# Causal attention with the values two steps behind, ScalarE's share of the linear attention's quotients, and the output stored by chunk

## What was changed

In the causal attention the values of step st - 2 are multiplied in step st, between its first and its second own scores; before, those of step st - 1 behind the fourth. In the full attentions nothing moves. In the linear attention ScalarE adds the epsilon, the quotients of four tiles are taken one tile later, and the sums have two buffers. The second feed-forward block stores X in four chunks, each once its additions are made.

```diff
@@ -1080,7 +1080,11 @@
                     if 0 <= st < n_steps:
                         first = own.pop(0) if own else None
                         second = own.pop(0) if own else None
...
                         pe_scores(pe, st, 0)
+                        if causal and st >= 2:
+                            pe_values(pe, st - 2)
                         if first is not None:
                             pe_unit(pe, first, (1,))
                         pe_scores(pe, st, 1)
@@ -1092,9 +1096,11 @@
                             pe_unit(pe, second, (0,))
-                        if st:
+                        if not causal and st:
                             pe_values(pe, st - 1)
                     elif st == n_steps:
+                        if causal:
+                            pe_values(pe, st - 2)
                         pe_values(pe, st - 1)
@@ -1174,6 +1180,12 @@
                 sp.wait_ge(s["stored"], 16 * SLOT_TILES)
+                if tag == "second":
+                    for c in range(CHUNKS):
+                        sp.wait_ge(s["acc"], 2 * CHUNKS + c + 1)
+                        sp.dma_start(out[0, CHUNK * c:CHUNK * c + CHUNK, :].rearrange("(t p) d -> p t d", p=P),
+                                     X[:, CHUNK * c:CHUNK * c + CHUNK].rearrange("p (t d) -> p t d", d=D)).then_inc(s_out, 16)
+                    sp.wait_ge(s_out, 16 * CHUNKS)
 
@@ -1321,7 +1333,8 @@
                                                    op0=ALU.mult, op1=ALU.add)
-                ins.then_inc(s["acc"], 1)
+                    if t % CT == CT - 1:
+                        ins.then_inc(s["acc"], 1)
 
@@ -1466,7 +1479,7 @@
         s = phase_sems("linear", ("st", "mv", "ve", "rstd", "xh", "turned", "kept", "projected", "v", "relu", "tok", "made", "kv", "c",
-                                  "prod", "red", "den", "o", "qt", "qts", "sum", "own", "state", "oe"))
+                                  "prod", "red", "den", "o", "qt", "qts", "sum", "own", "eps", "rden", "state", "oe"))
         W, B = LW, LB
@@ -1481,8 +1494,9 @@
         BLOCK = arena(11056, N1)
+        EPS = arena(11200, 1)
         PROD = arena(4096, N)
-        RED = arena(16768, CT * N1)
+        RED = [arena(16768 + CT * N1 * i, CT * N1) for i in range(2)]
         TB = [bank(0), bank(1)]
@@ -1507,10 +1521,11 @@
                 pool.memset(BLOCK, 1.0).then_inc(s["made"], 1)
+                pool.memset(EPS, 1e-6).then_inc(s["made"], 1)
                 pool.wait_ge(s["made"], 1)
...
                                    pattern=[[-DH, H], [0, E1]], channel_multiplier=1).then_inc(s["made"], 1)
-                pool.wait_ge(s["made"], 2)
+                pool.wait_ge(s["made"], 3)
                 pool.affine_select(out=BLOCK, in_=BLOCK, compare_op=ALU.is_ge, fill=0.0, base=DH - 1,
@@ -1524,7 +1539,7 @@
                     if t == 0:
-                        pool.wait_ge(s["made"], 3)
+                        pool.wait_ge(s["made"], 4)
                         pool.tensor_tensor(STATE[0], OWN[0], BLOCK, ALU.mult).then_inc(s["state"], 1)
@@ -1578,24 +1593,21 @@
                     dve.wait_ge(s["prod"], t + 1)
-                    if t and t % CT == 0:
-                        dve.wait_ge(s["o"], t // CT)
-                    dve.tensor_reduce(RED[:, N1 * (t % CT):N1 * (t % CT) + N1], PROD.rearrange("p (n d) -> p n d", d=DH), AX.X,
+                    if t >= 2 * CT and t % CT == 0:
+                        dve.wait_ge(s["o"], t // CT - 1)
+                    dve.tensor_reduce(RED[t // CT % 2][:, N1 * (t % CT):N1 * (t % CT) + N1], PROD.rearrange("p (n d) -> p n d", d=DH), AX.X,
                                       ALU.add).then_inc(s["red"], 1)
...
                 def other_tiles(t):
-                    red = RED[:, N1 * (t % CT):N1 * (t % CT) + N1]
+                    red = RED[t // CT % 2][:, N1 * (t % CT):N1 * (t % CT) + N1]
                     dve.wait_ge(s["red"], t + 1)
...
                 def quotients(c):
-                    red = RED.rearrange("p (n e) -> p n e", e=E1)
-                    done = CT * (c + 1) - 1 + 2 * c
-                    dve.wait_ge(s["den"], done)
-                    dve.tensor_scalar(DEN, red[:, :, DH], 1e-6, None, ALU.add).then_inc(s["den"], 1)
-                    dve.wait_ge(s["den"], done + 1)
-                    dve.reciprocal(RDEN, DEN).then_inc(s["den"], 1)
-                    dve.wait_ge(s["den"], done + 2)
+                    red = RED[c % 2].rearrange("p (n e) -> p n e", e=E1)
+                    dve.wait_ge(s["eps"], c + 1)
+                    dve.reciprocal(RDEN, DEN).then_inc(s["rden"], 1)
+                    dve.wait_ge(s["rden"], c + 1)
                     dve.tensor_tensor(XH[:, CHUNK * c:CHUNK * c + CHUNK].rearrange("p (n d) -> p n d", d=DH), red[:, :, 0:DH],
@@ -1608,9 +1620,10 @@
                         other_tiles(t)
-                    if t % CT == CT - 1:
-                        quotients(t // CT)
-                dve.wait_ge(s["made"], 4)
+                    if t and t % CT == 0:
+                        quotients(t // CT - 1)
+                quotients(CHUNKS - 1)
+                dve.wait_ge(s["made"], 5)
                 for c in range(CHUNKS):
@@ -1658,7 +1671,7 @@
                     else:
-                        pe.wait_ge(s["den"], t - 2 + 2 * ((t - 2) // CT))
+                        pe.wait_ge(s["den"], t - 2)
                     for a, b in parts:
@@ -1736,6 +1749,15 @@
 
+                def denominators(c):
+                    act.wait_ge(s["den"], CT * (c + 1) - 1)
+                    if c == 0:
+                        act.wait_ge(s["made"], 4)
+                    else:
+                        act.wait_ge(s["rden"], c)
+                    den = RED[c % 2].rearrange("p (n e) -> p n e", e=E1)[:, :, DH]
+                    act.activation(DEN, den, ACT.Identity, bias=EPS).then_inc(s["eps"], 1)
@@ -1744,6 +1766,8 @@
                             sum_kept(t)
+                    if t % CT == CT - 1:
+                        denominators(t // CT)
                 for c in range(CHUNKS):
@@ -1754,17 +1778,12 @@
 
+    s_out = sem("output_stored")
     attention(True)
...
 
-    s_out = sem("output_stored")
-    with nc.Block() as block:
-        @block.sync
-        def _(sp):
-            sp.dma_start(out.rearrange("b (t p) d -> p (b t) d", p=P), X[:, :].rearrange("p (t d) -> p t d", d=D)).then_inc(s_out, 16)
-            sp.wait_ge(s_out, 16)
     top.close()
```

## What the kernel has to compute

```python
# causal attention
attn = jnp.einsum('bhqd,bhkd->bhqk', Q, K) * SCALE
attn = jnp.where(causal, attn, -jnp.inf)
attn = jax.nn.softmax(attn, axis=-1)
out = jnp.einsum('bhqk,bhkd->bhqd', attn, V)
...
# linear attention
kv_cumsum = jnp.cumsum(jnp.einsum('bhld,bhle->bhlde', k_prime, v), axis=2)
context = jnp.einsum('bhld,bhlde->bhle', q_prime, kv_cumsum)
norm = jnp.einsum('bhld,bhld->bhl', q_prime, jnp.cumsum(k_prime, axis=2))
output = context / (norm[..., None] + EPS)
...
# feed-forward block: full softmax attention, then one of 8 experts for each token
...
x = x + L0_attn_a(layernorm(x)); x = x + L0_ffn(layernorm(x))
x = x + L0_attn_b(layernorm(x)); x = x + L0_ffn(layernorm(x))
```

## The kernel as it stood

| | us |
|---|---|
| median of three runs | 2262.11 |
| the profiled execution | 2258.21 |
| its span | 2256.5 |
| TensorE matmuls busy | 2009.4 (89%) |
| VectorE busy | 1813.2 (80%) |
| ScalarE busy | 1621.8 (72%) |
| one maximum of a full unit and its share (L782), mean | 1.181, 1526.7 in all |
| one exponential (L840), mean | 0.589, 1349.6 in all |
| one 64 KB store of expert outputs (L1175), median from issue to landing | 1.5 |

### Its profile

One profiled execution on the slowest core, in us unless ns is written; L12 is line 12 of the kernel. 1 busy time (PEld: TensorE's weight loads), 2 busy tenths in 40 slices (PEclk: granted clock), 3 DMA queues, 4 the chain that ended last, 5 costly groups with the idle time before them and its releaser, 6 DMA issues. The chain is left out here.

```text
span 2256.5 us, 37131 instructions
## 1 busy us (share of the span) xinstructions
PE 2009.4 (89%) x13792; PEld 678.6 (30%) x13801; DVE 1813.2 (80%) x2234; ACT 1621.8 (72%) x3297; POOL 323.1 (14%) x590
## 2 busy tenths in 40 slices
PE   6878999977999999999987966789999999999876
PEld 3322222331222222222236743312222222222375
DVE  7778899639999999999923478799999999997333
ACT  5667888763888888888873421458888888888533
POOL 2211101132000000000013256500000000000122
PEclk9989999997999999999998979879999999999888
DMA  4310000003000000000011100230000000001011
GB/s 104 74 25 2 2 1 2 1 10 61 11 1 1 1 1 1 1 1 1 1 43 51 39 5 1 29 52 2 1 1 1 1 1 1 1 1 39 6 59 54
DMA packets 42232, 39.04 MB, mean 17 GB/s; under 512 B 6086, under 2 KB 34851, under 8 KB 42067
## 3 DMA queue, kind: packets, MB, share of 16 engines
q1 hardware_dynamic: 40018, 32.63, 7.1%
q0 software_dynamic: 2048, 4.20, 0.6%
HBM read 14.52 MB, written 7.86 MB: 10 GB/s over the span
## 5 line engine op out<-in xcount | busy, mean ns | idle before, releaser
L782 DVE TENSOR_REDUCE MX<-PS 128x2 f32<-128x1024 f32 (+2 forms) x1344 | 1526.7, 1181 | 107.7 <-PE PS L710 71.2
L840 ACT ACTIVATE AR<-PS 128x512 f32<-128x512 f32 (+2 forms) x2688 | 1349.6, 589 | 210.1 <-PE PS L730 208.3
L710 PE MATMUL PS<-KT,QT 48*128 48x512 bf16 (+3 forms) x2688 | 844.5, 386 | 65.1 <-DVE MX L782 53.8
L730 PE MATMUL PS<-QT,KT 51*128 51x512 bf16 (+2 forms) x2688 | 800.7, 378 | 44.5 <-ACT AR L840 11.7
L743 PE MATMUL PS<-AR,V 128*9 128x512 f32 (+3 forms) x5376 | 688.7, 584 | 3.2 <-ACT AR L840 2.2
L730 PEld LDWEIGHTS PS<-QT,KT 51*128 51x128 bf16 x2688 | 202.8, 94 | 779.4 <-ACT AR L840 646.5
L710 PEld LDWEIGHTS PS<-KT,QT 48*128 48x128 bf16 x2688 | 187.9, 94 | 310.3 <-DVE MX L782 288.9
L743 PEld LDWEIGHTS PS<-AR,V 128*9 128x9 f32 x5376 | 80.1, 88 | 161.3 <-issue 136.2
L801 POOL CAST MP<-NM 128x16 bf16<-128x16 f32 x48 | 9.5, 199 | 744.3 <-DVE NM L789 744.3
L828 POOL TENSOR_TENSOR XH<-AR,RC 128x128 f32<-128x128 f32 x48 | 19.5, 407 | 605.6 <-PE PS L730 480.5
L1350 ACT ACTIVATE AR<-PS,AR 128x128 f32<-128x128 f32 x192 | 54.4, 372 | 41.9 <-PE PS L1402 41.9
(11 more groups left out here) (217 smaller groups left out, 1342.1 us busy)
## 6 DMA issues: line engine op xcount, KB each, us to landing
KT<-AR SPq DMA_DIRECT2D x36, 128.0 KB
QT<-AR SPq DMA_DIRECT2D x48, 96.0 KB
QT<-in_L_ffn_W_dram SPq DMA_DIRECT2D x2, 2048.0 KB, 8.3
AR<-slot_in_dram SPq DMA_DIRECT2D x12, 256.0 KB, 4.3
slot_out_dram<-AR SPq DMA_DIRECT2D x48, 64.0 KB, 1.5
W2S<-in_L_ffn_W_dram SPq DMA_DIRECT2D x8, 256.0 KB, 4.9
slot_in_dram<-AR SPq DMA_DIRECT2D x1, 1536.0 KB, 7.3
QT<-AR SPq DMA_DIRECT2D x96, 6.0 KB
```

The source lines that it names most:

```text
L710: ins = pe.matmul(dst, q, k, start=True, stop=not diagonal)
L730: pe.matmul(dst[:, lo:CHUNK], k, q, start=True, stop=True).then_inc(s["filled"], 1)
L782: dve.tensor_reduce(mx_[:, i % 2, tt, 2 * pair:2 * pair + 2, part], src, AX.X, ALU.max).then_inc(s["max"], 1)
L840: act.activation(dst, bank(bank_of[n])[:, lo:CHUNK], ACT.Exp, scale=SCALE).then_inc(s["drained"], 1)
```

## On the chip

| | before | after |
|---|---|---|
| median, us (6 runs each) | 2261.82 | 2276.19 |
| lowest to highest, us | 2256.71 to 2266.65 | 2270.61 to 2279.57 |
| profiled execution, us | 2258.21 | 2277.83 |
| its span, us | 2256.5 | 2276.1 |

The account below looks back on a forecast made before the run. The causal attention decides, its step closed by a ring between TensorE and ScalarE, with VectorE's maxima needing nearly the same. 2262 + 12 (causal steps) + 1 (sums' copies) - 2 (linear attention) - 2.5 (store): about 2270 us, between 2250 and 2285.

Parts of the forecast that it names:

- sign: Whole kernel: slower, chance 0.50; within 0.3% 0.23; faster by over 0.3% 0.27.
- mechanism: Causal attention: first scores before the values and second scores behind them make each full-width step 0.12 to 0.22 us longer.
- The ring: Causal attention, full-width step: circle of waits between TensorE and ScalarE, 2.49 to 2.59 us after the change against 2.37 before.
- The stage: Causal attention: some 99 full-width steps, 12 to 22 us longer in all; 12 us taken.
- The lag itself buys nothing: Causal attention: values lagging by one step never waited for their exponentials, so a longer lag gains nothing.
- The copy of the sums at group ends: Causal attention, group ends: ScalarE's copy waits behind values issued a step later, a few tenths each, 1 us in all.
- The linear attention: Linear attention, bound by VectorE: four additions leave it, about 3 us saved at most, 2 us counted.
- The store by chunk: Kernel's end: last store took 5.1 us for 1 MB; a quarter of it takes about half, 2.5 us saved.

## Review

### Why the prediction held in its sign and mechanism, and where it missed

**The main cause.** In the causal attention the change put the values of two steps before between a step's first and second scores. That closes a longer ring between TensorE and ScalarE (a circle of waits that comes back to its start once a step): the first scores need the bank of the step before's second exponential, the values stand behind the first scores, and the next second scores behind the values and the first maxima's scores. The step grew from 2.37 to 2.59 us, and the stage by 13.9 us, where the medians of the kernel differ by 14.4 us (8 to 16 us by the interval of the ratio). With TensorE's old order put back alone the step was 2.37 us and the kernel took 2258.35 us, against 2276.19 us as changed.

**The ring, forecast as 2.49 to 2.59 us: right, at its upper bound.** The terms were read from one step of the trace before (0.65, 0.22 to 0.32, 0.98, 0.22, 0.42), and the trace after shows 0.65, 0.32, 0.98, 0.22, 0.42. The 0.22 us from the first maxima's scores to the second own scores is the term that the order of the halves decides (a half is 64 of the array's 128 rows; both stand in the same one): with the heads of the maxima's scores swapped, so that they lie in the other 64 rows than the second own scores, both started together, the step came back to 2.38 us and the kernel took 2261.33 us. That two such matrices run together is the statement of the Trainium skill, TensorEngine Tiling (Array Packing), Key Properties: tiles of the array "can execute LdWeights and Matmul in parallel". The traces agree: matrices of different halves start within 0.01 us of each other (372.95 us both), those of the same half 0.22 us apart.

**The stage, forecast as 12 us longer: 13.9 us, near by some luck.** The 12 us were the lower end, 99 full-width steps at 0.12 us. The step took the upper end, and 99 steps at 0.22 us are 22 us. The prediction said that narrower steps and the overlap of row halves may give some back. The trace shows it elsewhere: at group ends ScalarE's copies of the turned output waited 4.3 us in place of 20.8 us, and its copies of the maxima's rows 2.1 in place of 9.8 us. Before the exponentials it waited 35.7 us more, of which the full-width steps explain about 21 us (99 at 0.21 us), so the others lost as well. With the lag of two steps but the values behind the fourth scores, the copies of the turned output still waited 14.6 us, so most of what came back belongs to the place of the values too. By blocks of queries, measured at the copies of the sums, the last block lost 7.0 us, the one before 4.5 us, the second 1.0 us, and the first 1.5 us from its first exponential.

**The lag itself buys nothing: not refuted, but it is not free.** With the lag of two steps kept and the values behind the fourth scores, the step was 2.37 us. The time was 2264.7 us, 6.3 us more than with a lag of one there, of which the trace shows 2.8 us. The reason given, that values one step behind never waited for their exponentials, holds for the full-width step read, but not for the whole stage: TensorE's weight loads for the values waited for exponentials 48 times before the change, 15.7 us together, and 15 times after it, 5.9 us. No gain in time came of it.

**The copy of the sums at group ends, forecast as 1 us: 1.8 us.** ScalarE's idle time before it grew from 1.3 to 3.1 us in the causal attention. That the two other copies at group ends would wait less was not in the sum.

**The linear attention, forecast as 2 us saved: the step that failed.** The prediction counted the four additions that leave VectorE and asked only whether something else would be held up on VectorE. VectorE did gain more than forecast, 4.5 us from the first products to the last quotients; the four additions had taken it 3.2 us. But it was not asked where the additions go: on ScalarE the last one stands ahead of the copies of the output, so the first copy, which had run under VectorE's last tiles, waited for the last of them. Last quotients to last addition took 12.9 us instead of 4.8 us. So this stage lost 3.6 us in the trace (67.0 against 63.4 us) where 2 us of gain were forecast. With the last addition moved behind three copies the stage took 61.0 us, 2.4 us less than before the change, which is the gain that was forecast; the kernel took 2268.16 us, 8 us less by the medians and 6.0 us of it in this stage. Against this, with only TensorE's old order put back the kernel was 0.26% faster than before, 5 us by the medians, more than the traces of these stages add up to; that difference is not explained, and the causal attention may so have cost more than the 13.9 us of the traces.

Much of the late end is TensorE's clock. After 4.04 us of waiting it was granted 0.50 (1.2 GHz), and eight matrices of the projection took 2.05 us instead of 1.13; one projection followed the other 3.6 us later, where before the change it was 2.2 to 2.8 us. With TensorE's old order put back, which leaves this stage as changed, it waited 4.03 us and was granted 0.50 again. With the copies first its longest wait there was 2.99 us and the clock stayed at 1.00 (2.4 GHz). The Trainium skill, TensorE: Matmul & The Clock Gate, What's actually happening, has the array at 1.2 GHz when idle and at 2.4 GHz when busy, and no level between; the two windows, 0.50 and 1.00, agree.

**The store by chunk, forecast as 2.5 us saved: 3.2 us.** Each quarter landed 2.3 to 2.8 us after its issue, against 5.1 us for the whole; the separate block at the end went too, and its share was not measured alone. Only the last quarter is left behind the last addition.

### What to carry to other kernels

Before an operation is moved on an engine that works through its instructions in order, as TensorE and ScalarE do in this kernel's program, write down the ring that each PSUM bank closes: which exponential frees it, what stands between its scores and the next ones. Here scores issued earlier did not fill ScalarE's gap, because the new ring was longer than the old: the gap grew from 0.31 to 0.52 us. And when work moves to an idle engine, look at what stands behind it there: its place in that engine's order can cost more than the work (0.41 us of work here, 6 us of order in the traces).

### What the runs showed of the hardware

Which 64-row half a small matrix uses decides whether it costs time: the same matrices in another order of halves made a step 2.38 instead of 2.59 us. And a wait of 4.04 us on TensorE was followed by a granted clock of 0.50 for the rest of the stage, in which TensorE was busy for 10.84 of 14 us; a wait of 2.99 us in the same place was not. A store of the whole output took 5.1 us from issue to landing, a quarter of it 2.3 to 2.8 us.
